# A fused attention and mixture-of-experts layer: another order of the front, output projection in eight parts, half of the turned visit rows on ScalarE

**Trace summary.** How to read it: one execution, slowest core, us unless ns; L and a number is a source line. 1 busy time by engine, 2 the same in 40 slices (tenths; PEclk the granted TensorE clock), 3 DMA queues, 4 the chain that set the end, 5 groups by cost and what they waited for, 6 DMA issues and landing times.

```text
span 2179.1 us, 29901 instructions; the slowest of 8 cores (2133.3 to 2179.1 us)
## 1 busy us (share of the span) xinstructions
PE 1986.2 (91%) x12776; PEld 1100.3 (50%) x12820; DVE 585.7 (27%) x1149; ACT 333.0 (15%) x569; POOL 553.9 (25%) x616
## 2 busy tenths in 40 slices
PE   4998899997778777999999999998899998999999
PEld 3654564554643334654565465444464444654444
DVE  4665444435421111111122211012110012210453
ACT  3432233222210001111100110100001100011000
POOL 1100332332321223212222232233322332221320
PEclk7999999999999888999999999999999998999999
DMA  9920799997999544998999999933899535999994
GB/s 250 207 54 20 123 169 178 161 169 160 168 175 185 114 97 83 171 163 176 159 162 148 175 164 167 170 53 66 148 169 175 105 68 93 170 166 197 236 219 152
DMA packets 117778, 326.08 MB, mean 150 GB/s; under 512 B 29008, under 2 KB 29520, under 8 KB 113552
## 3 DMA queue, kind: packets, MB, share of 16 engines
q0 software_dynamic: 88128, 259.20, 72.0%
q1 hardware_dynamic: 29520, 64.98, 9.2%
HBM read 622.87 MB, written 43.65 MB: 306 GB/s over the span
## 4 chain that ended last, share of the span: by engine, by line
PE 72%; DMA 18%; DVE 3%; issue 2%; POOL 2%; another core or an unknown queue 1%; ACT 1%; DVEq 1%; SPq 0%; ACTq 0%
PE ps L785 27%; PE ps L801 13%; PE ps L756 11%; PE ps L771 7%; PE ps L614 5%; PE ps L730 4%; DMA RING<-w_down_b,IDX 4%; DMA RING<-sw_gate_up 3%; DMA RING<-w_gate_up,IDX 3%; DMA VB<-x_prefix 2%; DMA RING<-sw_down_b 2%; POOL RING L1385 2%; PE ps L630 2%; DMA y_slots<-VB 1%; DMA OA<-x_main 1%
## 5 line engine op out<-in xcount | busy, mean ns | idle before, releaser
L785 PE MATMUL ps<-XN,RING 128*128 128x512 bf16 x2816 | 621.0, 382 | 6.3 <-DMA RING<-sw_gate_up 5.8
L785 PEld LDWEIGHTS ps<-XN,RING 128*128 128x128 bf16 x2816 | 275.9, 98 | 338.5 <-issue 9.8
L756 PE MATMUL ps<-VB,RING 128*128 128x0 bf16 x3872 | 360.4, 245 | 43.5 <-DMA RING<-w_gate_up,IDX 22.0
L1385 POOL DMA_INDIRECT RING<-w_gate_up,IDX x242 | 248.0, 1025 | 489.7 <-PE ps L785 143.7
L756 PEld LDWEIGHTS ps<-VB,RING 128*128 128x128 bf16 x3872 | 306.1, 98 | 96.8 <-DMA RING<-w_gate_up,IDX 28.8
L801 PE MATMUL ps<-RING,A 128*128 128x512 bf16 x1408 | 314.7, 385 | 12.2 <-DMA RING<-sw_down_a 8.6
L771 PE MATMUL ps<-RING,VB 128*128 128x0 bf16 x1452 | 223.9, 298 | 10.3 <-DMA RING<-w_down_b,IDX 5.1
L801 PEld LDWEIGHTS ps<-RING,A 128*128 128x128 bf16 x1408 | 138.3, 99 | 184.1 <-issue 15.4
L1184 DVE TENSOR_TENSOR A<-A,ps 128x512 bf16<-128x512 f32 x88 | 60.5, 688 | 597.5 <-PE ps L785 597.5
L771 PEld LDWEIGHTS ps<-RING,VB 128*128 128x128 bf16 x1452 | 105.8, 99 | 113.4 <-DMA RING<-w_down_b,IDX 7.1
L1176 DVE TENSOR_TENSOR VB<-GSR,ps 128x512 bf16<-128x512 f32 (+7 forms) x121 | 62.1, 513 | 346.4 <-PE ps L756 261.8
(11 more groups left out here) (177 smaller groups left out, 1184.5 us busy)
## 6 DMA issues: line engine op xcount, KB each, us to landing
RING<-sw_gate_up POOLq DMA_DIRECT2D x88, 512.0 KB
y_slots<-VB SPq DMA_DIRECT2D x81, 256.0 KB
RING<-sw_down_a POOLq DMA_DIRECT2D x32, 512.0 KB
OA<-x_main SPq DMA_DIRECT2D x8, 1024.0 KB, 17.7
VB<-x_prefix SPq DMA_DIRECT2D x8, 1024.0 KB, 10.7
RING<-wq_oc POOLq DMA_DIRECT2D x16, 512.0 KB
RING<-wo_fq POOLq DMA_DIRECT2D x16, 512.0 KB
OA<-x_main SPq DMA_DIRECT2D x32, 256.0 KB, 8.7
```

The source lines that it names most:

```text
L756: ins = t.matmul(PS[FILL[n][half][0]][:, 0:nt].shape_from_register(shape_of(j, 0)), piece(p + half)[:, ic * 128:(ic + 1) * 128], VB[:, XR0 ...
L785: ins = t.matmul(PS[FILL[n][2 * tt + half][0]][:, :], piece(p + half)[:, ic * 128:(ic + 1) * 128], XN[:, ic * NT + tt * 512:ic * NT + tt * ...
L1385: g.indirect_dma_start(piece(n, width), None, src.ap(), bass.IndirectOffsetOnAxis(ap=IDX[:, col:col + 1], axis=0), bounds_check=last, oob_ ...
```

**Timings so far.**

| what | before |
|---|---|
| time of the profiled execution | 2181.21 us |
| span of its slowest core (core 7) | 2179.1 us |
| spans of the 8 cores | 2133.3 to 2179.1 us |
| busy: PE, PEld, DVE, ACT, POOL | 91%, 50%, 27%, 15%, 25% |
| longest piece of the chain in the first 260 us | 37.75 us, DMA VB<-x_prefix, from 32.78 us |
| PE idle before L745 (turning visit rows) | 42.4 us, 25.2 us of it released by DVE at L1169 |
| DVE L1184 (a product out of PSUM, 128x512), x88 | 688 ns each |

**Computes.**

```python
# B, S, DM = 4, 2048, 2048;  H, KVH, HD = 16, 4, 128;  E = 8, TOP_K = 2, I = 1408, SI = 5632
xn = _layernorm(x, axis=-1)
x = x + _L0_attn_ref(xn, Wq, Wk, Wv, Wo) + _L0_ffn_ref(xn, router_w, w_gate, w_up, w_down, ...)

def _L0_attn_ref(x, Wq, Wk, Wv, Wo):
    q, k, v = x @ Wq.T, x @ Wk.T, x @ Wv.T        # split into heads
    q = q * cos + _rotate_half(q) * sin
    k = k * cos + _rotate_half(k) * sin            # k, v repeated for 4 heads each
    qf, kf = jax.nn.elu(q) + 1.0, jax.nn.elu(k) + 1.0
    def step(carry, inp):
        state, z = carry
        q_s, k_s, v_s = inp
        state = state + k_s[..., :, None] * v_s[..., None, :]
        z = z + k_s
        num = jnp.einsum('bhe,bhed->bhd', q_s, state)
        den = jnp.einsum('bhe,bhe->bh', q_s, z)[..., None] + EPS
        return ((state, z), num / den)
    _, out = jax.lax.scan(step, init, (qf_t, kf_t, v_t))
    return out.transpose(1, 0, 2, 3).reshape(bsz, seq_len, H * HD) @ Wo.T

def _L0_ffn_ref(...):
    shared = jnp.einsum('ts,sh->th', jax.nn.silu(x @ sw_gate) * (x @ sw_up), sw_down)
    probs = jax.nn.softmax(x @ router_w.T, axis=-1)
    top_w, top_i = jax.lax.top_k(probs, TOP_K)     # top_w divided by its sum -> combine
    h = jax.nn.silu(jnp.einsum('th,ehi->eti', x, w_gate)) * jnp.einsum('th,ehi->eti', x, w_up)
    expert_out = jnp.einsum('eti,eih->eth', h, w_down)
    routed = jnp.einsum('eth,te->th', expert_out, combine)
    return routed + jax.nn.sigmoid(x @ shared_gate_w)[:, None] * shared
```

**Patch.** In the front VectorE goes through all main row blocks with only the statistics of prefix block 0 among them; the other prefix blocks follow as steps of the schedule. TensorE takes the V projection of main blocks two blocks later, blocks 6 and 7 behind the router. The steps of the prefix, the routing, the rotations (`ro`) and the clearing of the visit rows (`kz`, a step of its own now) have new places. The output projection has 8 parts of 2 pieces in place of 4 parts of 4, with one addition into the output rows per part, and visit steps may come between any two parts. The second half of each turned block of visit rows goes to one of the three routed banks and is copied by ScalarE. `cost` weighs gate and up of visit 8 with 1.0 and of visits 9 and 10 with 4.0 in place of 2.8, and a part of the output projection with 1.9.

```diff
@@ -70,29 +70,39 @@
 ORDER = [0, 1, 2, 8, 3, 4, 5, 9, 6, 10, 7]
+LOOP_V = 6
 EARLY = 4
...
 def make_schedule():
-    front = [("mv", i, 0) for i in range(TCH)]
-    front.append(("t2", 0, 0))
-    beside = {0: [], 1: [("px", 3, 0)], 2: [("rk", 0, 0), ("gr", 0, 0), ("ps", 6, 0)], 3: [("px", 4, 0), ("gr", 1, 0)],
-              4: [("pd", 6, 0), ("ps", 7, 0)], 5: [("pd", 7, 0), ("px", 5, 0), ("gr", 2, 0)], 6: [],
-              7: [("px", 6, 0), ("gr", 3, 0)]}
+    front = [("mv", i, 0) for i in range(LOOP_V)]
+    front += [("t2", 0, 0), ("mv", 6, 0), ("rk", 0, 0), ("px", 1, 0), ("ps", 2, 0), ("gr", 0, 0), ("mv", 7, 0), ("pd", 2, 0)]
+    beside = {0: [("px", 2, 0), ("ps", 3, 0)], 1: [("pd", 3, 0), ("gr", 1, 0)], 2: [("px", 3, 0), ("ps", 4, 0)],
+              3: [("pd", 4, 0), ("gr", 2, 0)], 4: [("px", 4, 0), ("ps", 5, 0)],
+              5: [("pd", 5, 0), ("px", 5, 0), ("ps", 6, 0)], 6: [("pd", 6, 0), ("gr", 3, 0)],
+              7: [("px", 6, 0), ("ps", 7, 0), ("pd", 7, 0)]}
     for i in range(8):
         front += [("mk", i, 0), ("pt", i // 2, i % 2)] + beside[i]
-    for i in range(4):
-        front += [("pv", i, 0), ("pt", 4 + i // 2, i % 2)]
+    turns = [("pt", i, hh) for i in range(4, TCH) for hh in range(2)]
+    for i in range(TCH):
+        front.append(("pv", i, 0))
         if i == 1:
-            front.append(("px", 7, 0))
-    front += [("pv", 4, 0), ("pt", 6, 0), ("pt", 6, 1), ("pv", 5, 0), ("pt", 7, 0),
-              ("pv", 6, 0), ("pt", 7, 1), ("tk", 0, 0), ("kt", 0, 0), ("ro", 0, 0), ("pv", 7, 0), ("ro", 0, 1)]
+            front += [("px", 7, 0)]
+        for _ in range(2 if i == 4 else 1):
+            if turns:
+                front.append(turns.pop(0))
+        if i == 4:
+            front += [("tk", 0, 0), ("kt", 0, 0)]
+        if i >= 5:
+            front.append(("ro", 0, i - 5))
+    front.append(("kz", 0, 0))
     for i in range(8):
         front.append(("pk", i, 0))
-        if i < 3:
-            front += [("ro", 0, 2 * i + 2), ("ro", 0, 2 * i + 3)]
+        if i < 2:
+            front += [("ro", 0, 2 * i + 3), ("ro", 0, 2 * i + 4)]
         if i == 2:
+            front.append(("ro", 0, 7))
             front.append(("ex", 0, 0))
@@ -106,9 +116,11 @@
             turn += 1
-        if i < 2:
-            main += [("ro", 1, 2 * i + 4), ("ro", 1, 2 * i + 5)]
-        if i == 1:
+        if i == 0:
+            main.append(("ro", 1, 4))
+        if i < 3:
+            main.append(("ro", 1, i + 5))
+        if i == 2:
             main.append(("ex", 1, 0))
@@ -133,8 +145,8 @@
     main.append(("xo", 0, 0))
-    for fq in range(4):
-        main += [("wo", fq, ctg) for ctg in range(4)]
+    for part in range(8):
+        main += [("wo", part, ctg) for ctg in range(4)]
 
@@ -185,10 +197,10 @@
     if kind == "rg":
-        return 2.8
+        return 2.8 if a < NE else 1.0 if a in ORDER[:EARLY] else 4.0
     if kind == "rd":
         return 1.5 if a < NE else 0.5
-    return {"q": 2.0, "ro": 0.25, "sa": 0.4, "sb": 0.4, "as": 0.7, "an": 1.5, "af": 0.8, "wo": 3.8, "rx": 1.0,
+    return {"q": 2.0, "ro": 0.25, "sa": 0.4, "sb": 0.4, "as": 0.7, "an": 1.5, "af": 0.8, "wo": 1.9, "rx": 1.0,
             "sg": 8.0, "sd": 10.3}.get(kind, 0.0)
@@ -212,7 +224,7 @@
 
-GROUPS = {"px": 0, "t2": 0, "gr": 0, "ex": 0, "fx": 0, "xo": 0, "cb": 0, "gy": 0, "kt": 0, "ps": 0, "pd": 0, "rg": 2, "sg": 4, "sd": 4}
+GROUPS = {"px": 0, "t2": 0, "gr": 0, "ex": 0, "fx": 0, "xo": 0, "cb": 0, "gy": 0, "kt": 0, "ps": 0, "pd": 0, "kz": 0, "rg": 2, "sg": 4, "sd": 4}
 STEP_GROUPS = [GROUPS.get(k, 1) for k, _, _ in SCHED]
@@ -225,7 +237,7 @@
     if kind == "wo":
-        return 4 if b == 0 else 0
+        return 2 if b == 0 else 0
     if kind == "rd":
@@ -248,7 +260,7 @@
     elif _k == "wo" and _b == 0:
-        FREED += [after(("wo", _a, 3))] * 4
+        FREED += [after(("wo", _a, 3))] * 2
     elif _k == "rg":
@@ -281,8 +293,11 @@
             banks = [7]
+        elif kind == "rx" and b % 2 == 0:
+            banks = [7]
         elif kind == "rx":
-            banks = [7]
+            banks = [RBANK[r % 3]]
+            r += 1
         elif kind == "rk":
@@ -399,6 +414,7 @@
     PT = nc.alloc_psum_tensor("pt", [128, 1024], BF16)
+    PSB = [p.bitcast(BF16) for p in PS]
 
@@ -528,6 +544,7 @@
         s_route, s_hot, s_tok = sem("slots_ready"), sem("slots_marked"), sem("token_table")
+        s_clr = sem("rows_cleared")
         s_ones = sem("ones_ready")
@@ -717,19 +734,19 @@
 
-            def wo(n, fq, ctg):
-                p = PIECE0[POS[("wo", fq, 0)]]
-                if fq == 0 and ctg == 0:
+            def wo(n, part, ctg):
+                p, first = PIECE0[POS[("wo", part, 0)]], 8 * (part % 2)
+                if part == 0 and ctg == 0:
                     emptied(t, POS[("af", 31, 0)], 0)
...
                     bank_free(t, n, k)
-                for cc in range(16):
+                for cc in range(8):
                     if cc % 4 == 0 and ctg == 0:
...
                     for k in range(2):
-                        ins = t.matmul(PS[FILL[n][k][0]][:, :], head(cc, 2 * ctg + k),
+                        ins = t.matmul(PS[FILL[n][k][0]][:, :], head(first + cc, 2 * ctg + k),
                                        piece(p + cc // 4)[:, (cc % 4) * 512:(cc % 4 + 1) * 512],
-                                       start=(cc == 0), stop=(cc == 15))
+                                       start=(cc == 0), stop=(cc == 7))
                 ins.then_inc(s_grp, 1)
@@ -740,14 +757,16 @@
                 bank_free(t, n, 0)
+                turned = PSB[FILL[n][0][0]] if hh else PT
                 for c in range(8):
                     ic = hh * 8 + c
-                    ins = t.transpose(PT[:, c * 128:(c + 1) * 128], xrow(k)[:, ic * 128:(ic + 1) * 128], IDB[:, :])
+                    ins = t.transpose(turned[:, c * 128:(c + 1) * 128], xrow(k)[:, ic * 128:(ic + 1) * 128], IDB[:, :])
                 ins.then_inc(s_grp, 1)
...
                 if i == 0:
+                    emptied(t, POS[("rx", j, 2 * VSUB[j] - 2)], 0)
                     emptied(t, POS[("rx", j, 2 * VSUB[j] - 1)], 0)
@@ -808,18 +827,18 @@
                     router(ct - 1)
-                if ct >= 2:
-                    v_project(POS[("mv", ct - 2, 0)], "mv", ct - 2)
+                if ct >= 4:
+                    v_project(POS[("mv", ct - 4, 0)], "mv", ct - 4)
             router(TCH - 1)
-            v_project(POS[("mv", TCH - 2, 0)], "mv", TCH - 2)
+            v_project(POS[("mv", 4, 0)], "mv", 4)
             logits_turn()
-            v_project(POS[("mv", TCH - 1, 0)], "mv", TCH - 1)
+            v_project(POS[("mv", 5, 0)], "mv", 5)
 
...
                     project(n, kind, a)
-                elif kind == "pv":
+                elif kind == "pv" or kind == "mv" and a >= LOOP_V:
                     v_project(n, kind, a)
@@ -902,15 +921,13 @@
                     keep_logits(i - 2)
-                if i >= 5:
-                    prefix_normalize(i - 5)
-                if i >= 4:
-                    prefix_statistics(i - 4)
+                if i == 6:
+                    prefix_statistics(0)
+            prefix_normalize(0)
             keep_logits(TCH - 2)
-            prefix_statistics(4)
+            prefix_statistics(1)
             v.memset(ap(OAB, VPRE + 128, [129, TCH * KVH], [1, 1]), 1.0).then_inc(s_ones, 1)
             keep_logits(TCH - 1)
-            prefix_statistics(5)
             v.wait_ge(s_lturn, 1)
@@ -1083,7 +1100,6 @@
                 v.scalar_tensor_tensor(rt(192, 192 + NBLK), rt(NBLK, 2 * NBLK), 128.0, rt(0, NBLK), ALU.mult, ALU.add)
-                v.memset(VB[:, HR0:XROW0 + 2 * DM], 0.0)
                 v.drain()
@@ -1093,6 +1109,10 @@
                 v.tensor_tensor(T2[:, 24:32], T2[:, 24:32], T2[:, 16:24], ALU.mult)
+
+            def clear_rows(n):
+                v.wait_ge(s_grp, GROUP0[n])
+                v.memset(VB[:, HR0:XROW0 + 2 * DM], 0.0).then_inc(s_clr, 1)
 
@@ -1154,7 +1174,8 @@
 
-            def wo_add(n, fq, ctg):
+            def wo_add(n, part, ctg):
+                fq = part // 2
                 v.wait_ge(s_xo[fq][ctg], 32)
@@ -1163,10 +1184,10 @@
             def routed_x(n, j, i):
-                sub, hh = i // 2, i % 2
+                sub = i // 2
                 cols = min(128, VSIZE[j] - sub * 128)
                 v.wait_ge(s_grp, GROUP0[n] + 1)
-                v.tensor_copy(ap(VB, XR0 + hh * 8 * VM + sub * 128, [VM, 8], [1, cols]),
+                v.tensor_copy(ap(VB, XR0 + sub * 128, [VM, 8], [1, cols]),
                               ap(PT, 0, [128, 8], [1, cols])).then_inc(s_free[7], 1)
@@ -1219,6 +1240,8 @@
                     keep_tokens(n)
+                elif kind == "kz":
+                    clear_rows(n)
                 elif kind == "ro":
@@ -1231,7 +1254,7 @@
                     wo_add(n, a, b)
-                elif kind == "rx":
+                elif kind == "rx" and b % 2 == 0:
                     routed_x(n, a, b)
@@ -1294,6 +1317,13 @@
 
```

(36 more changed lines are left out.)

**After the run.** New time over old: 1.011, so slower.

The changed kernel takes 2203.87 us, the median of its runs, against 2177.0 us before: a ratio of 1.011, 95% interval 1.0089 to 1.0131. I had forecast 2122 us. In a later set of runs, beside 19 new runs of the kernel before (median 2171.8 us), it took 2203.97 us, ratio 1.0136 (1.0074 to 1.0197). So it is slower, by 1.1 to 1.4%. Now and then a die runs an execution at a lower granted clock; the medians in this document are over all executions, while ratios, intervals and means over executions leave those slow ones out, so a ratio is not exactly the quotient of two medians.

A forecast was written before the change was run, and what follows sets the result against it. Bounds taken in turn: TensorE waiting for rows, a full weight stream from 240 to 700 us, then waits for output projection weights and issue. 12 + 32 + 8 + 3 = 55 us; 2177 - 55 = 2122 us, range 2090 to 2152.

The forecast's parts named there:

- Better spacing of the last empty visits: Beside the shared expert, late in the kernel: spacing the last empty visits better was to give 3 us.
- 12 of TensorE's 14.9 us of waits for normalized main rows: At the start: VectorE passes on main rows 5 to 7 without the prefix, giving back 12 of 14.9 us.
- the 37.8 us of a prefix load in the chain: At the start: VectorE was said to stand 37.8 us waiting for the first prefix row, holding up main rows.
- The way to the other side: Prefix work among routing steps limits VectorE, weight stream starts 25 us later, other gains only 15: 2187 us; slower: 0.06.
- 32 of TensorE's 84.6 us idle between 500 and 900 us: Smaller output projection pieces and visit 8's lower weight: 20 us back from 700 to 900 us, 12 before.
- The shift of the third visit: The fourth visit's lower weight moves part of the third from the full weight stream into the underused 700 to 900 us.
- 8 of the 25.2 us of waits for VectorE's copies: Transposes of visit rows: turned halves on two engines and banks save perhaps 8 of 25.2 us.
- The doubled additions: Output projection: 32 more additions at 0.69 us, 22 us of VectorE, 27% busy, so off the path.

**Why the prediction was wrong.**

I forecast 2122 us, 55 us less; measured were 2203.87 us against 2177.0 us, ratio 1.011 (1.0089 to 1.0131), and 1.0136 in a second set of runs.

**The main cause** is where the new schedule puts steps: two interleaving weights (1.0 for gate and up of the empty visit 8, 4.0 for those of the empty visits 9 and 10) and one step of the front, the statistics of the last prefix block. With equal weights for all visits and that one step moved, all other parts of the change kept, the kernel took 2161.35 us, 0.9942 (0.9901 to 0.9983) of the kernel before and 42.6 us less than the changed kernel. So these three entries cost more than all the rest of the change gains. How the 42.6 us divide is shown in part only. Moving the step took 13.5 us off the front. The weight 4.0 put alone into the kernel before made it 1.0055 (1.0019 to 1.0092) times as long; taken out of the changed kernel it brought the ratio from 1.0136 (1.0074 to 1.0197) to 1.0075 (1.0051 to 1.0099), two intervals that overlap. The weight 1.0 was never run alone.

**Better spacing of the last empty visits was to give 3 us: the sign is wrong.** I took the spacing of empty visits (9 and 10, beside the shared expert) for harmless. But they need no weights from memory, and a list that is spread by weights has a fixed length: what the empty visits take beside the shared expert, the filled ones lose. Over the eight cores the mean time from the gate-up activations of visit 9's first to its last step grew from 69 to 94 us, and the three filled visits ahead of it were packed into 464 us in place of 485 (first chip). Where they stand the DMA was full already (share 1.03 from 900 to 1000 us before the change, 0.43 beside visit 9 from 1400 to 1500 us), and the waits for the shared expert's own weights grew from 11.5 to 20.8 us (mean) with this weight alone. That part of the kernel grew by 7.7 us in the mean, and with the whole change by 6.7 us on one chip and 13.5 us on another.

**12 of TensorE's 14.9 us of waits for normalized main rows were to come back, as no prefix row would stand ahead of them: no such wait was there.** The 14.9 us were over at 18.2 us, before VectorE came to any prefix row (59.0 us): 11.6 us until the first main block had landed and was normalized, 3.3 us for the second. TensorE before and VectorE in the changed kernel:

```profile
11.63 3.25 PE L580 MATMUL ps<-ID,A 128*128 128x128 f32 x16 [11.63 <-DVE A L872]
18.15 3.41 PE L580 MATMUL ps<-ID,A 128*128 128x128 f32 x16 [3.27 <-DVE A L872]
...
54.30 0.16 DVE L889 RECIPROCAL MV<-MV 128x1 f32<-128x1 f32 x1 [12.84 <-DMA xn_rows<-A]
```

The first two waits are still there after the change (11.4 and 3.4 us), and a third of 4.8 us has come: VectorE, now further ahead, stood 12.8 us until normalized rows that it wanted to write over were stored. Summed, the wait grew from 15.1 to 19.8 us (means). I had taken the 37.8 us of a prefix load in the chain for a wait of VectorE. It was the length of a transfer; the load held VectorE for 1.1 us, at 70 us. VectorE's timeline before shows what it did stand for:

```profile
34.55 1.35 DVE L872 TENSOR_SCALAR A<-OA,MV 128x2048 f32<-128x2048 f32 x1
58.79 0.28 DVE L898 COPY OA<-ps 9x128 f32<-9x128 f32 x1 [22.90 <-PE ps L591]
```

It waited 22.9 us for the router's logits, and TensorE had the router behind a V projection that waited 14 us for its weights. The change took that away with another of its parts, the V projection two blocks later (V weights 14.1 to 3.8 us, means), and the eighth main block was turned at 80.8 us in place of 96.3. At the end of the main K projection 7.6 us were gained. That there was a gain at all is luck as far as my step goes: it came from a wait that I had not read.

**What was lost behind it was not in the sum.** The statistics of the last prefix block came to stand behind VectorE's placing of the tokens. ScalarE's square root for it stood 16.2 us, the copies behind it in ScalarE's order could not free the bank, and TensorE waited 12.9 us for them (2.6 before, mean); its granted clock in the 20 us around fell to 0.67. The front ended at 225.4 us, 5.2 later than before. With that one step ahead of the placing the wait was 1.2 us and the front ended at 211.9 us. The Trainium skill, "PSUM — Partial Sum Buffer", section "Engine vs sequencer instructions", says that the queues of ScalarE, VectorE and GpSimd are strict FIFO; this trace agrees: the bank was filled at 139.8 us, and its copy began at 153.81 us, behind the square root at 153.23. The way to the other side that I had named, with VectorE as the limit in this stretch and 2187 us, had the place right, but not the path over ScalarE; and the first visit's first activation came 2.7 us later (mean), not 25.

**32 of TensorE's 84.6 us idle between 500 and 900 us were to come back: next to nothing did.** The attention part took 629.1 us against 631.8 on one chip and 631.1 against 625.9 on another. Freeing the pieces of the output projection in pairs worked: the wait for its weights went from 10.2 to 3.9 us on the slowest core, and with four parts put back it rose again to 12.4 us (mean), the stretch up to the shared expert growing by 13 us. What the eight parts cost I had not in the sum. The additions wait for x rows that are fetched when attention is done, and a part of half the size lets TensorE run 7.1 us ahead of them in its two pairs of banks and not 14: it stood 19.9 us for VectorE in two places on the slowest core (2.7 us before), 9.3 us of it with both pairs full and 9.2 us for a product that the third visit's down projection needs and that stood behind the additions. With four parts again both waits were 0.0 us in the mean, and the down projection waited 3.3 us for ScalarE in their place.

The shift of the third visit beside the projection had a cost of its own. More weights were then loaded beside the x rows, and the fourth addition began 38.4 us after the first load of x rows was issued, in place of 33.3 us (means); with equal weights for all visits it was 29.4 us, and the 9 us of the down projection were gone. The Trainium skill, "DMA: Bandwidth & Descriptors", section "Queues, rings and completion order", says that each DMA engine goes round-robin between the queues it has work for; a slower landing of x rows beside more weights fits that, though no run here separates the queues. I had counted idle DMA time as free without asking what has to land in it.

**8 of the 25.2 us of waits for VectorE's copies were to come back, with turned halves on two engines:** the wait for VectorE's copies fell to 3.4 us on the slowest core, and 7.2 us came up at ScalarE's copies (2.3 for the turned half, 4.9 behind a copy of results). With both halves on VectorE again the wait was 23.5 us, and behind the front that kernel took 10.8 us more than the one with the moved statistics step (means, one execution each). That points to a gain near the forecast one, but what it is worth in time stays open, for the executions of one kernel differed by more on that chip, and the changed kernel was not timed there.

**The doubled additions were to be off the path.** This holds for their work (VectorE is 27% busy before and after) but not for their place: they wait for the x rows, and others wait behind them.

What stays open: the weight 1.0 of visit 8 was never run alone. By difference it is the largest piece: the changed kernel without the weight 4.0 took 2159.2 us in the mean over cores and executions, with equal weights and the moved step 2129.0 us, and the step explains 13.5 of these 30.2 us at most. Equal weights and the moved step together took 14.5 us from the attention part (631.1 to 616.6 us, mean, one chip). With the step alone that part took 632.8 us on cores 0 to 3 of another chip, with the weights alone 635.4, against 635.7 and 630.6 for the changed kernel on two chips; why the two give more together was not settled.

**What to carry to other kernels.**

A weight in an interleaving should stand for what the neighbours compete for: here an empty visit that moves no data took room from items that fill the DMA, and the kernel became longer. After reordering, walk down each helper engine's own list for instructions that wait on something produced later than before; everything behind them waits too, whatever the engine's busy share. A length in the chain of work is not a wait: look up in the timeline which instruction stood, and for what.

**What the runs showed of the hardware.**

The kernel before took 2177.0, 2206.58, 2171.8 and 2172.43 us in four sets of runs, the last three on three chips. That is a wider spread than the effect under study, so ratios were only taken within one chip.

A prefix load stood with 37.8 us in the chain of work and held its reader for 1.1 us. The first eight loads of x rows (256 KB each), issued while the weight stream filled the DMA, took 10 to 35 us to land on one core of the changed kernel; the last eight, issued at 750 us, took 3 to 6 us.

Two cores that work on one sequence ended 14 to 25 us apart in the first profiles of both kernels, and which of them is first changes between executions of one kernel (cores 4 and 5: 2154.4 and 2130.4 us in one execution of the changed kernel, 2145.7 and 2167.7 us in the next). The slowest core was core 7 before and core 2 after. The page of one core would have shown a gain of 43.9 us on core 7 (2179.1 to 2135.2 us) in a kernel that is slower; means of a stretch over all cores did not mislead in this way.
